# Further idle TensorE products in the waits of a two-layer decoder kernel

## What was changed

A helper `keep_busy(place, count)` moves to the top and issues `count` idle products of 128x128 by 128x128 into `place`. It is called at more places. On these 20 lines or so rests everything; no other engine's program is touched. Before the mixes of the last tile, TensorE also waits until the last scores have been read (`shifted`), since that bank then takes the idle products.

```diff
+        def keep_busy(place, count=2):
+            for _ in range(count):
+                PE.matmul(place, ident, ident, start=True, stop=True)
...
         out_sums = [bank[7][:, 0:D], bank[6][:, 0:D]]
+        idle_part = bank[2][:, 0:P]
         QUERY, SCORE, MIX, OUT, ZTURN = 1, 2, 3, 4, 5
...
         def tensor_cross():
             ends(PE, 1)
             for m in range(T + ZTURN):
+                if m < SCORE + 1:
+                    keep_busy(out_sums[0], (6, 0, 4)[m])
                 run(cross_score, m - SCORE)
                 run(cross_out, m - OUT)
                 run(cross_norm_turn, m - QUERY)
+                if m in (QUERY, SCORE):
+                    keep_busy(out_sums[0], 4 * m - 2)
                 run(zone_norm_turn, m - ZTURN)
                 run(cross_turn, m - MIX)
+                if m == T + MIX - 1:
+                    PE.wait_ge(shifted, 4 * T)
+                    keep_busy(idle_part, 4)
                 run(cross_query, m - QUERY)
                 run(cross_mix, m - MIX)
+                if m >= T + MIX - 1:
+                    keep_busy(idle_part, (6, 16, 0)[m - T - MIX + 1])
...
         def tensor_zone_routes():
             PE.wait_ge(r_ld.sem, r_ld.n)
             PE.matmul(bank[6][0:R0, 0:B], rw1[:], pooled[:], start=True, stop=True).then_inc(z_hid, 1)
+            keep_busy(idle_part, 2)
             PE.wait_ge(z_tanh, 1)
             PE.matmul(bank[7][0:B, 0:E0], rh[:], rw2[:], start=True, stop=True).then_inc(z_logits, 1)
+            keep_busy(idle_part, 12)
             PE.wait_ge(z_step.sem, z_at["counted"])
             ...
+            keep_busy(idle_part, 14)
             PE.wait_ge(z_step.sem, z_at["placed"])
...
         def tensor_zones():
             ends(PE, 2)
             tensor_zone_routes()
+            keep_busy(idle_part, 16)
             PE.wait_ge(z_step.sem, z_at["listed"])
             ...
+            keep_busy(bank[4][:, 0:P], 6)
             for g in range(GROUPS):
                 PE.wait_ge(z_added, ZHALVES)
                 ...
+            keep_busy(bank[4][:, 0:P], 12)
             PE.drain().then_inc(pe_end, 1)
...
-        def keep_busy():
-            for _ in range(2):
-                PE.matmul(narrows[:, 0:P], ident, ident, start=True, stop=True)
...
         def tensor_layer():
             ...
             PE.wait_ge(r_step.sem, r_at["made"])
+            keep_busy(narrows[:, 0:P], 12)
             for k in range(ENS_FROM):
                 run(causal_score, k - 1)
                 run(causal_spread_root, k - 2)
+                keep_busy(narrows[:, 0:P])
                 run(causal_mix, k - 1)
                 run(causal_turn, k)
                 run(causal_out, k - 2)
-                keep_busy()
+                keep_busy(narrows[:, 0:P])
                 run(causal_project, k)
                 run(causal_sum, k - 1)
-                keep_busy()
+                keep_busy(narrows[:, 0:P])
                 run(ens_turn, k - 2)
```

## The computation

```python
x = x + linear_attention(layernorm(x), ...)            # 16 heads of 8
x = x + cross_attention(layernorm(x), ctx_512, ...)    # 16 heads of 64, softmax
x = x + zone_ffn(layernorm(x), ...)                    # router on the mean of a sequence, 3 of 8 zones
x = x + chunked_causal_attention(layernorm(x), ...)    # 8 heads of 16, rmsnorm
x = x + ensemble_ffn(layernorm(x), ctx_512, itok, ...) # 8 gated projections, relu
x = x + expert_ffn(layernorm(x), ...)                  # 2 of 16 experts per token, silu gate, layernorm

def _L0_xattn_ref(q, kv, Wq, Wk, Wv, Wo, bo):
    ...
    scores = jnp.einsum('bhnd,bhmd->bhnm', qh, kh) * scale
    attn = jax.nn.softmax(scores, axis=-1)
    out = jnp.einsum('bhnm,bhmd->bhnd', attn, vh)
    ...
    return out @ Wo + bo

def _L0_ffn_ref(x, W1, b1, W2, b2, Wa, Wb):
    pooled = x.mean(axis=1)
    h = jnp.tanh(pooled @ W1 + b1)
    logits = h @ W2 + b2
    probs = jax.nn.softmax(logits, axis=-1)
    top_p, top_i = jax.lax.top_k(probs, TOP_K)
    ...
        z = jax.nn.gelu(x @ Wa[e]) @ Wb[e]
        zone_outputs = zone_outputs + z * w[:, e, None, None]
    return x + zone_outputs
```

## The kernel as it stood

| | us |
|---|---|
| median of 3 runs | 733.63 |
| the profiled execution | 731.71 |
| its span in the profile | 730.4 |
| TensorE busy | 632.0 |
| linear attention ends, cross attention begins | about 56 |
| routes of the zones | 200 to 210 |
| first ticks of the fused loop | 333 to 372 |
| score products of tile 0 (from 60.03) and of tile 1 (from 68.03) | 1.16 and 1.98 |
| query products of tile 2 (from 72.38) | 2.41 |
| granted TensorE clock, mean of the core | 0.95 |

### Profiler output for the unedited kernel

One profiled execution on the slowest core, in us unless ns is written; L12 is line 12 of the kernel. 1 busy time (PEld: TensorE's weight loads), 2 busy tenths in 40 slices (PEclk: granted clock), 3 DMA queues, 4 the chain that ended last, 5 costly groups with the idle time before them and its releaser, 6 DMA issues.

```text
span 730.4 us, 20275 instructions
## 1 busy us (share of the span) xinstructions
PE 632.0 (87%) x6543; PEld 497.8 (68%) x6543; DVE 449.3 (62%) x1687; ACT 339.8 (47%) x814; POOL 285.9 (39%) x512
## 2 busy tenths in 40 slices
PE   5996998999559999995899999898967899999980
PEld 3665877777339999984678878687845566666660
DVE  5985899999334444434555667655646666666665
ACT  3643756666226666653445544343332244444440
POOL 3413565565332222214422222431524555555551
PEclk9997999999859999999999999999999799999995
DMA  7491000000099999907930000000111133232225
GB/s 206 80 331 32 20 21 21 18 17 18 1 165 154 171 172 142 136 1 200 372 122 1 2 2 2 16 16 3 41 42 59 56 85 83 81 88 81 81 74 180
DMA packets 86166, 61.96 MB, mean 85 GB/s; under 512 B 21056, under 2 KB 75968, under 8 KB 85936
## 3 DMA queue, kind: packets, MB, share of 16 engines
q1 hardware_dynamic: 81584, 54.01, 35.7%
q0 software_dynamic: 2528, 5.20, 2.0%
q10 hardware_dynamic: 1952, 1.45, 0.7%
HBM read 37.42 MB, written 23.22 MB: 83 GB/s over the span
## 4 chain that ended last, share of the span: by engine, by line
PE 51%; DVE 18%; issue 17%; POOL 8%; ACT 3%; DMA 2%; DVEq 1%; POOLq 0%; ACTq 0%; SPq 0%
PE banks L953 6%; PE banks L1826 5%; PE banks L1827 5%; PE banks L1844 5%; PE banks L1300 3%; PE banks L945 3%; PE banks L1836 3%; DVE top L755 3%; DVE pr L757 2%; DVE tot L767 2%; POOL rstd L313 2%; DVE h L320 2%; POOL routed_rows L1749 2%; PE banks L936 2%; PE banks L938 2%
## 5 line engine op out<-in xcount | busy, mean ns | idle before, releaser
L313 POOL TENSOR_TENSOR rstd<-ve,neghalf 128x1 f32<-128x1 f32 x80 | 45.1, 563 | 173.2 <-DVE ve L307 173.2
L1972 POOL DMA_INDIRECT answers<-yn,answer_at x47 | 49.2, 1048 | 65.7 <-DVE yn L1936 64.1
L1844 PEld LDWEIGHTS banks<-narrow_mem,ghid 128*128 128x128 f32 x376 | 50.0, 195 | 31.1 <-issue 31.1
L1300 PE MATMUL banks<-wpo,ghid 128*128 128x128 f32 x512 | 64.7, 279 | 2.6 <-DVE X L1438 2.6
L1105 DVE TENSOR_TENSOR YT<-YT,banks 128x64 f32 x104 | 23.0, 221 | 70.5 <-PE banks L961 63.0
L1910 DVE TENSOR_TENSOR ghid<-ghid,banks 128x512 f32<-128x512 f32 x47 | 32.3, 686 | 53.9 <-PE banks L1827 53.9
L1300 PEld LDWEIGHTS banks<-wpo,ghid 128*128 128x128 f32 x512 | 60.1, 192 | 5.6 <-issue 2.4
L1139 POOL CAST zx<-HT 128x128 fp32r x104 | 28.6, 300 | 86.5 <-PE banks L938 77.6
L1671 ACT ACTIVATE ghid<-banks 128x512 f32<-128x512 f32 x64 | 38.3, 598 | 51.9 <-PE banks L1292 48.5
L1844 PE MATMUL banks<-narrow_mem,ghid 128*128 x376 | 51.1, 280 | 8.5 <-DVE yn L1928 7.8
L320 DVE TENSOR_SCALAR h<-X,mv,rstd 128x128 f32<-128x128 f32 x80 | 40.4, 516 | 24.4 <-POOL rstd L313 23.5
(11 more groups left out here) (279 smaller groups left out, 1627.5 us busy)
## 6 DMA issues: line engine op xcount, KB each, us to landing
routed_rows<-pad_row SPq DMA_DIRECT2D x1, 16576.5 KB, 107.0
w<-in_L_ffn_W SPq DMA_DIRECT2D x2, 4096.0 KB, 27.0
gb<-in_gamma_beta SPq DMA_DIRECT2D x47, 128.0 KB, 3.0
xg<-routed_rows SPq DMA_DIRECT2D x47, 64.5 KB
narrow_mem<-in_L_ffn_Wa SPq DMA_DIRECT2D x1, 2048.0 KB, 12.2
wpi<-in_proj_inT SPq DMA_DIRECT2D x1, 1024.0 KB, 18.5
ctxT<-in_ctxT SPq DMA_DIRECT2D x32, 32.0 KB, 2.3
ctxd<-in_ctx SPq DMA_DIRECT2D x32, 32.0 KB, 2.2
```

The costliest lines, as they stand in the source:

```text
L313: POOL.tensor_tensor(z.rstd[n % 2][:], z.ve[n % 2][:], neghalf[:, 0:1], ALU.pow).then_inc(z.root, 1)
L1300: m = PE.matmul(narrows[:, j * P:(j + 1) * P], ghid[e % 2][:, c, j * P:(j + 1) * P], wpo[:, e, c, :], start=(c == 0), stop=(c == CX - 1))
L1844: m = PE.matmul(bank[5][:, 0:D], prodT[n % 2][:, c, :], narrow_mem[:, bass.ds(e + c * D, D)], start=(c == 0), stop=(c == C1 - 1))
L1972: POOL.indirect_dma_start(a["answers"], bass.IndirectOffsetOnAxis(ap=answer_at[n % ANSWERS][:, 0:1], axis=0), yn[n % ANSWERS][:], None).th ...
```

## Measured

Faster: a run takes 0.56% less time than it did.

| | before | with the change |
|---|---|---|
| median of 20 runs, us | 730.6 (726.87 to 734.98) | 727.21 (725.05 to 730.6) |
| ratio | | 0.9944, 95% interval 0.9926 to 0.9961 |
| span in the profile, us | 730.4 | 726.8 |
| granted TensorE clock, mean of the core | 0.95 | 0.971 |
| TensorE busy, us | 632.0 | 653.2 |

The change saves 0.56%, about 4.1 us of 730.6 us, with an interval of 2.8 to 5.4 us. The kernel before, timed again beside it, varies by 8 us between its runs, so that its first three runs (median 733.63 us) stood in the upper half; the ratio is what to read.

The account below looks back on a forecast made before the run. TensorE was taken to wait for other engines, then run its chained products at half clock. Net savings of 2.3, 2.0 and 0.7 us sum to 5.0 us, giving 728.6 us, range 725.0 to 732.5 us.

Parts of the forecast that it names:

- the sum's three terms: Net savings forecast: cross attention's first ticks 2.3 us, zones 2.0 us, change to the fused loop 0.7 us; sum 5.0 us.
- First ticks of the cross attention: Second query gains 1.7 us, second score 0.8 us, third query 0.4 us; less overruns, net 2.3 us.
- The first six products: Cross attention's start: six idle products (1.3 us) overrun the wait for the normed tile by 0.4 us.
- Zones' routes: List products gain 1.4 us, widening and turning products 2.1 us, overruns cost 1.5 us; net 2.0 us.
- the list products: Zones' routes, from 206.90 to 209.68 us: these products halve in time, giving 1.4 us.
- the first widening and turning products: Zones' routes, after 212.71 us: these products give 2.1 us.
- 1.5 us of overruns: Zones: 14 products (3.1 us) in a 2.71 us wait, 16 (3.5 us) in 3.04 us, plus cross attention's last ticks.
- Change to the fused loop: Overrun costs 0.8 us, products behind gain 1.1 us, two later clock falls perhaps 0.4 us; net 0.7 us.
- The step that failed: Fused loop's start: 14 products behind the last table fill outlast the 4.69 us wait by 0.8 us.
- The strongest way to the other side: Clock falls at cross attention's end; groups of 12, 14, 16 overrun 2.4, 3.3, 3.8 us; about 740 us; slower overall 0.07.

## Afterwards

### Why the prediction was right

The forecast was 728.6 us, faster, with a saving of 5.0 us. Measured were 727.21 us against 730.6 us, ratio 0.9944 (0.9926 to 0.9961), a saving of about 4.1 us. The absolute time came out below the forecast only because the kernel before, timed again, took 3 us less than the 733.63 us from which the forecast had been taken off. The direction and the mechanism held. Of the sum's three terms two were somewhat too large, and the third, for the change to the fused loop, had both its cost and its gain far too small, which cancel in part.

**The main cause** of the saving is the granted clock of TensorE on two stretches where its products are next in the chain. In the kernel before it stood at 0.50 (1.2 GHz) from about 63 to 73 us, in the first ticks of the cross attention, and from 199 to 216.5 us, in the zones' routes; with the change it stood at 1.00 (2.4 GHz) in both. With the idle products of the first ticks alone, the first mix came 14.80 us behind the first query instead of 17.43 us, exactly as with the whole change, while the routes fell to half clock as before. With the idle products of the routes and of the end of the cross attention alone, the zones' first narrowing product came 16.79 us behind the pooling product (the router's first) instead of 18.26 us, and the first ticks ran at half clock as before. Each gain is where its products stand. The Trainium skill, page "TensorE: Matmul & The Clock Gate", section "What's actually happening", has it that the array is throttled by default and that activity releases the throttle. The trace agrees: in the window from 200 to 206 us TensorE was busy for 0.94 us at a clock of 0.50 before, and for 6.00 us at 1.00 after.

This is shown by the profiles. The times show the saving of the whole change, but not of its parts: with the products of the first ticks alone the ratio was 0.9979 (0.9948 to 1.001), with those of the routes and the cross attention's end 0.9998 (0.9966 to 1.0031), with those around the change to the fused loop 0.9988 (0.9957 to 1.0019). Together that is 0.35% against 0.56% for the whole.

**First ticks of the cross attention: forecast 2.3 us net, measured 1.95 us.** From the first query to the first mix the five kernels with these idle products took 14.79 to 14.80 us and the three without 17.33 to 17.50 us. The second query gained 1.73 us (forecast 1.7 us), the second scores 0.83 us (0.8 us), but the third query only 0.20 us on the way to the first mix (0.4 us). The four idle products ahead of the first scores cost 0.13 us; 0.2 us had been put down for all groups but the first. The first six products cost 0.68 us instead of 0.4 us: they started at 55.91 us and held the first turn until 57.33 us, while VectorE had its tile ready at 56.52 us. The two behind the turn cost nothing (turn to query took 0.64 us, before 0.66 us).

**Zones' routes: forecast 2.0 us net, measured 1.5 us between the two profiles.** The forecast had 1.4 us of gain at the list products (those that write each slot's rows, zone and share) and 2.1 us at the first widening and turning products; they are 1.24 and 1.58 us. It had 1.5 us of overruns. Measured are 0.51 us by the time the list products start (the group of 14 outlasts VectorE by 0.6 us), 0.57 us at the group of 16, and 0.26 us at the end of the cross attention, where the last output products start 2.55 us behind the last mix instead of 2.29 us. The gain before these 0.26 us, 1.74 us, rests on one profile of the kernel before, and that one had the clock back early: the stretch from the pooling product to the first narrowing product took 18.26, 18.84 and 18.96 us in the three kernels without idle products there, and 16.51 to 16.79 us in the four that keep those of the routes and of the cross attention's end. Between the averages lie 2.06 us, less 0.26 us 1.8 us net.

**Change to the fused loop: forecast 0.7 us net; two of its terms were far too small.** The overruns were put at 0.8 us and are 2.8 us. The step that failed is the one that counted only the 14 products before the loop's first turn. Those cost 1.4 us, and the 12 before the zones' drain, for which no term was put down, cost 1.4 us more: VectorE's last additions ended at 329.13 us, but the engines enter the next stage only when TensorE has drained as well, and the next stage began at 330.6 us. With both groups of 12 taken out of the whole change, the first turn came 2.87 us sooner. The gain was put at 1.5 us and is larger: without the 24 products the clock fell at once, and 2.1 of the 2.87 us were lost again before the first ensemble product, the first one behind the loop's six starting ticks. From the first turn back, TensorE's transposes of the zones' outputs, to that product, all three kernels with the full groups took 44.7 us; the four whose loop was untouched took 43.87, 45.65, 45.62 and 45.76 us, 45.2 us on average. Against that average the groups gain 0.5 us; against the one profile of before they lose 0.9 us. Without them the whole change had a ratio of 0.9961 instead of 0.9944, and the two intervals overlap. By the profiles, what they are worth stays open between a loss of 0.9 us and a gain of 1 us. With the two groups of 12 alone taken out the stretch took 43.97 us, 0.8 us less than with them, so by the profiles the change would be better without these two; the ratios, 0.9926 (0.9898 to 0.9954) and 0.9944, don't separate that.

**The sum.** By the averages over the profiles the three terms are 1.95, 1.8 and 0.5 us, an estimate of about 4.2 us, which agrees with the 4.1 us by which the times differ. Between the two profiles alone they give 1.95, 1.5 and -0.9 us.

**The strongest way to the other side** was a clock that falls anyway at the end of the cross attention, with idle products that then take twice as long and outlast their waits. It didn't happen in the whole change, but it is real. With the 26 idle products of the last ticks left out, TensorE sat idle for 3.40 us, the clock fell, the group of 12 behind the router's second product took 4.93 us instead of 2.94 us, and the stretch from the pooling product to the zones' first narrowing product took 19.12 us, against 18.26 to 18.96 us without any idle products in it. It cost 2.6 us against the whole change and not the 9.5 us of overruns that the forecast had put down, because the clock came back before the group of 12 had ended, so the groups of 14 and 16 ran at full clock. That profile is of the slowest of 12 executions; the median of this kernel was still 0.42% below the kernel before.

**What neither the forecast nor the change explains** is 1.28 us of the 3.60 us between the two profiles, behind the first ensemble product, where the instructions are the same. From there to the last product the eight profiles took 335.0 to 337.3 us in no order of kernels. No run shows a cause for it. It is taken as scatter, and it makes the agreement of the two spans, 726.8 and 730.4 us, with the forecast look better than the three terms between these profiles do.

Three readings of the forecast were loose, and none changes its sum. It spoke of sixteen query products, but the row has 16 records of eight products; of about 120 idle products, but the profile with the change has 260 more records of TensorE, which are 130; and it took 0.45 us for two idle products from a row that lasts 0.61 us. Groups of 12, 14 and 16 lasted 2.94, 3.39 and 3.84 us: about 0.22 us for each further product, and 0.3 us more for the group.

### What to carry to other kernels

Idle products pay where TensorE sits through a long wait and its next products are the chain: price them as what the products behind them save at full clock (here 2.6 us in the first ticks), less what the group outlasts its wait (0.7 us). Find the wait's true end first; ahead of a drain it is the moment when the last other engine drains, since every engine stands behind it. See that the clock is still up when a group begins: with one open wait of 3.40 us ahead of them, the same groups of the routes gained nothing in the profile.

### What the runs showed that was not expected

- Idle products issued at half clock can bring it back. With those of the cross attention's end left out, the clock fell near 198 us; 2 and then 12 idle products kept TensorE busy from 199 us, and the clock was at 1.00 before the 12 had ended at 205.3 us. The 14 behind them took 3.39 us, as at full clock.
- The clock also falls where no single wait is long. In the kernel before it fell at 185.9 us, and from 178 us until then TensorE had no wait above 1.23 us.
- The same instructions get the full clock in one execution and not in another. With the loop untouched, half clock lasted from 331 to 349 us in one profile, and in another it came in three short pieces near 337, 355 and 368 us. A fall near 185 us was in five of eight profiles, and the stretch around it, from the first mix to the pooling product, took 125.3 to 125.9 us with it and 124.0 to 124.3 us without. The Trainium skill, page "TensorE: Matmul & The Clock Gate", section "What's actually happening", says of the slow products at a kernel's start that their number differs from run to run of one kernel; the stretches here, in the middle of kernels, differ in the same way. The kernel before spans 8 us between its runs and the changed one 5.6 us, but what decides a fall in one execution was not shown.
